# Masked sums of a sparse-pattern attention moved from GpSimd and ScalarE to VectorE, with the row-maximum chunks given new places in the order of work

## The chip, the cores and the metric

The kernel runs on one core of a Trainium2 chip. Time is device microseconds for one execution, the median of several. The engines named are TensorE (PE; PEld is its weight load), VectorE (DVE), ScalarE (ACT), GpSimd (POOL) and SyncE (SP), which issues all DMAs here.

## The reference, cut to what matters

Input x is 2 x 1024 x 128. A small feed-forward half step (int4-rounded weights plus a low-rank part) stands before and after a six-layer transformer; in each layer, with 16 heads of 8:

```python
smask = (np.bitwise_and(i[:, None], i[None, :]) == 0)      # 1024 x 1024
scores = einsum('bhqd,bhkd->bhqk', q, k) * scale
scores = scores * smask                                    # masked scores are 0, not -inf
a = softmax(scores, axis=-1)
att = einsum('bhqk,bhkd->bhqd', a, v) @ wo + bo
h = _ln(h + att, g1, be1)
h = _ln(h + gelu(h @ w1 + b1) @ w2 + b2, g2, be2)
```

Since a masked score is 0, it still has the weight exp(0 - rowmax). So with em = exp(-rowmax), the numerator gets em times (sum of all values minus sum of the allowed values), and the denominator gets em times the number of masked keys (nm). These two corrections are the "masked sums" that the change moves.

## The kernel before, in words

The two sequences ("halves of the batch", 0 and 1) alternate. The program is a row of phases; in a full phase one sequence (`cur`) has its attention, the other one (`tb`) has the tail of its layer (division by the denominator, output projection, layer norm, MLP, layer norm), and then its next layer's q, k, v (`nxt`). There are 14 phases: one that only prepares q, k, v, one with attention but no tail, ten full ones in a loop of five (two phases a turn), one with attention and tail but nothing next, and one last tail. Each of the engines runs through the same list `FLOW` of 78 steps per phase: step (u, c) is chunk c of 16 of head set u of 4, eight MLP steps `f1` stand at steps 11 to 18, and six `end` steps close it. The order on each engine is thus written out by hand, by the places `AT_...` and by tables; every engine is in order, and semaphores tie them.

For each chunk of 512 scores: TensorE makes scores in PSUM (`second_pass`, L748), ScalarE exponentiates them (`exp_scores`, `probs`, L1024), VectorE computes the low half of a bf16 split (`split_weights`, `plo`, L1511), and TensorE multiplies both halves by the values (`weigh`, L759 and L765, into `sums`).

The row maxima are found ahead of that in a pass of their own, for two head sets at a time ("half" s): 23 chunks c0 to c22, each a product on TensorE (`max_scores`, L729, into the two-buffered `s1`) and a reduction on VectorE (`reduce_max`, L1489 for c0 and c1 together, else L1492). When all 23 are done, VectorE negates (`negate_max`, `mneg`, L1500, one step later), TensorE turns (L794, two steps later), ScalarE copies (`mturn`, L1040), and in the third and fourth steps TensorE (L803) and ScalarE (`row_maxima`, `mrow`, L1049, two pieces) spread them; SP sends `mrow` into the queries (`maxima_rows`, L569). Half 1 of the present sequence runs early in the phase, half 0 of the next one late in it.

The queue of SP is in order too. In a phase it waits for `mrow` of half 1 and sends it (L569), then waits until all engines have passed step 33 (`clear`, `MARK`), and only then sends the spread queries (`xq`, L562) and the permuted keys (`km`, L606), for which c0 of half 0 waits.

```python
                if cur is not None:
                    maxima_rows(S, 1, 0)
                if prev is not None:
                    clear(Z, n)
                if nxt is not None:
                    sp.wait_ge(S.q4_done, 1)
                    maxima_queries(S, 0)
                    sp.wait_ge(S.k_perm, 1)
```

The masked sums: TensorE multiplies values by a mask (`masked_sums`, L816, two PSUM banks "c"); ScalarE subtracts them from their total (L1089, L1091, into `csum`) and makes em (L1083); GpSimd multiplies `csum` by em (L1248) and em by the count nm (L1253), and adds them to `den` and `num` of the first three head sets near the end of the phase (L1258, L1263). VectorE does the fourth set (L1519, L1525). Line numbers in this text are those of the kernel before.

Of the kernel before, what the change touches and what calls it, by code (L numbers as in the profile page):

```python
# [16 lines left out]
SETS = 4  # L17
# [139 lines left out]
def maxima(cur, nxt):  # L157

    places = {}
    if cur:  # L160
        for c in range(MAX_CHUNKS):
            places[1, c] = at(START_1) + STEPS_1 * c // MAX_CHUNKS
    if nxt:
        for c in range(MAX_CHUNKS):
            places[0, c] = at(START_0) + STEPS_0 * c // MAX_CHUNKS
    return places
# [57 lines left out]
def build(nc, x, wq, wk, wv, wo, w1, w2, acols, tcols, rows, lnf, fw, fbias, fa, fb,  # L224
          ident, masks, kextra, qrows, xrows, mrows, perm, mask7d, pos, nmask, x1d, out):
    with ExitStack() as ctx:
# [94 lines left out]
        class Signals:  # L321

            def __init__(self, tag):
# [31 lines left out]
                self.den_sum, self.num_sum = sem("den_sum" + tag), sem("num_sum" + tag)  # L355
                self.den_last, self.num_last = sem("den_last" + tag), sem("num_last" + tag)
                self.inverted, self.spread = sem("inverted" + tag), sem("spread" + tag)
                self.c_weighed, self.counted = sem("c_weighed" + tag), sem("counted" + tag)
# [277 lines left out]
        def _(pe):  # L636
# [41 lines left out]
            def run(ph, n):  # L678
# [278 lines left out]
        def _(act):  # L957
# [34 lines left out]
            def run(ph, n):  # L992
# [92 lines left out]
                def masked_sums(g):  # L1085

                    W.filled(act, ("c", g))
                    if g == 0:
                        act.copy(total[:], W.bank(("c", 0))[:, 0:1]).then_inc(S.total_ready, 1)  # L1089
# [12 lines left out]
                for i, place in enumerate(FLOW):  # L1102
# [4 lines left out]
                    if cur is not None:  # L1107
# [5 lines left out]
                        if i - at(AT_MASKED) in (0, 1):  # L1113
                            masked_sums(i - at(AT_MASKED))
# [64 lines left out]
        def _(pool):  # L1179
# [56 lines left out]
            def run(ph, n):  # L1236
# [5 lines left out]
                def weigh_c():  # L1242

                    pool.wait_ge(S.em_ready, 1)
                    done(pool.memset(em[:, 0:1], 0.0))  # L1245
                    W.freed(pool, ("c", 0))
                    W.freed(pool, ("c", 1))
                    pool.tensor_tensor(csum[:], csum[:], em[:], ALU.mult).then_inc(S.c_weighed, 1)  # L1248
                    pool.wait_ge(S.c_weighed, 1)

                def count_masked():

                    pool.tensor_tensor(em[:], em[:], nm[:], ALU.mult).then_inc(S.counted, 1)  # L1253
# [474 lines left out]
```

## Time and profile before

| what | value |
|---|---|
| median of 3 runs | 1636.02 us (1635.03 to 1638.57) |
| profiled execution | 1637.18 us, of which its span is 1635.4 us |
| TensorE busy, granted clock | 1275.5 us (78%), 0.891 of full on average |
| VectorE busy | 1277.1 us (78%) |
| ScalarE busy | 960.5 us (59%) |
| GpSimd busy | 441.1 us (27%) |
| one full phase | 123.6 to 129.6 us |

A full phase is about 126 us long, and the ten full ones are most of the time. Two engines are equally busy, and neither is full over the whole span, so the shares don't say what bounds it: each stretch of a phase has to be read by itself. The fourth part of the page (the chain of work that ended last) gives TensorE 46%, VectorE 30%, "issue" 9% and ScalarE 8%.

### The profile page before, as it was taken

The numbers are of one execution on the slowest core, as the hardware profiler recorded it, in microseconds if no ns is written. First come the engines' busy times: TensorE is split into PE (matmuls) and PEld (weight loads), VectorE is DVE, ScalarE is ACT, GpSimd is POOL, SyncE is SP. The second block draws the span as 40 slices with busy tenths as digits, with TensorE's granted clock in tenths as the row PEclk, the third lists the DMA queues.
The fourth block names the chain that finished last, engine by engine and source line by source line (L and its number), as shares of the span: only waits on it lengthen the run. The fifth ranks groups of instructions, "written<-read, shape, count | busy, mean of one in ns | idle before, by whom it ended". The sixth has DMA issues, their size and how long they took to land.

```text
span 1635.4 us, 30836 instructions
## 1 busy us (share of the span) xinstructions
PE 1275.5 (78%) x10950; PEld 955.3 (58%) x10950; DVE 1277.1 (78%) x2498; ACT 960.5 (59%) x1739; POOL 441.1 (27%) x638
## 2 busy tenths in 40 slices
PE   3588788888788788787887878878868878787774
PEld 2256665665665665656656656656656666565554
DVE  6789769769768868868968957977976986986875
ACT  5356556657557556656756646656646665665641
POOL 6301321321312312412312322132142132132424
PEclk8579789899799899979979979989989989988886
DMA  3333303304203112221130330330430330420000
GB/s 73 91 67 91 67 1 69 67 1 90 64 6 69 35 34 57 51 52 32 38 67 20 72 69 2 68 68 1 90 69 1 69 68 1 90 63 1 2 30 26
DMA packets 62339, 78.93 MB, mean 48 GB/s; under 512 B 10248, under 2 KB 49176, under 8 KB 57308
## 3 DMA queue, kind: packets, MB, share of 16 engines
q1 hardware_dynamic: 62176, 76.79, 21.2%
q8 instruction: 98, 1.61, 0.4%
q14 instruction: 65, 0.53, 0.1%
HBM read 11.36 MB, written 2.10 MB: 8 GB/s over the span
## 4 chain that ended last, share of the span: by engine, by line
PE 46%; DVE 30%; issue 9%; ACT 8%; DMA 4%; SPq 1%; POOL 0%; DVEq 0%; ACTq 0%; POOLq 0%
DVE plo L1511 10%; PE sums L765 7%; DVE mx L1492 6%; PE s L872 6%; PE s L748 5%; PE s L729 5%; PE work L882 5%; DMA km<-xn 3%; ACT probs L1024 3%; PE sums L759 3%; DVE stats L1356 2%; PE work L816 2%; PE work L844 2%; PE work L639 2%; PE work L830 2%
## 5 line engine op out<-in xcount | busy, mean ns | idle before, releaser
L1024 ACT ACTIVATE probs<-s 128x512 f32<-128x512 f32 (+1 forms) x768 | 437.8, 575 | 388.2 <-PE s L748 374.2
L1511 DVE TENSOR_TENSOR plo<-probs 128x512 bf16<-128x512 f32 (+1 forms) x768 | 547.0, 728 | 114.3 <-ACT probs L1024 90.4
L1492 DVE TENSOR_REDUCE mx<-s 128x1 f32<-128x512 f32 (+3 forms) x600 | 346.7, 593 | 138.0 <-PE s L729 132.7
L748 PE MATMUL s<-qs,ks 128*128 128x128 f16 (+4 forms) x1584 | 307.0, 280 | 61.6 <-ACT probs L1024 34.0
L729 PE MATMUL s<-km,xq 68*128 68x128 f16 (+5 forms) x1584 | 231.2, 254 | 87.8 <-DVE mx L1492 69.2
L765 PE MATMUL sums<-probs,vbh 128*96 128x128 bf16 (+4 forms) x2208 | 277.8, 240 | 9.8 <-ACT probs L1024 7.1
L765 PE MATMUL sums<-plo,vbh 128*96 128x128 bf16 (+4 forms) x2208 | 269.9, 237 | 0.0
L729 PEld LDWEIGHTS s<-km,xq 68*128 68x128 f16 x1584 | 123.7, 118 | 192.9 <-DVE mx L1492 112.9
L765 PEld LDWEIGHTS sums<-probs,vbh 128*96 128x96 bf16 x2208 | 196.2, 129 | 49.3 <-issue 20.1
L748 PEld LDWEIGHTS s<-qs,ks 128*128 128x128 f16 x1584 | 130.9, 102 | 114.9 <-ACT probs L1024 59.9
L765 PEld LDWEIGHTS sums<-plo,vbh 128*96 128x96 bf16 x2208 | 187.3, 128 | 2.0
L1193 POOL TENSOR_SCALAR rstd<-mv 128x4 f32<-128x4 f32 (+1 forms) x58 | 15.7, 270 | 571.8 <-DVE mv L1359 571.5
L1304 POOL COPY vbh<-v_hl 32x128 bf16<-32x128 bf16 x192 | 96.5, 503 | 218.5 <-issue 180.9
L872 PE MATMUL s<-ht,w_sb 128*128 128x512 f32 x192 | 111.9, 670 | 2.3 <-ACT ht L1056 1.8
L882 PE MATMUL work<-w_sb,hid 128*128 128x128 f32 x768 | 101.4, 275 | 0.0
L1245 POOL MEMSET em<- 128x1 f32 x12 | 1.2, 98 | 354.4 <-ACT em L1083 354.4
L639 PE MATMUL work<-ident_sb,xn 128*128 128x128 f32 x176 | 34.8, 331 | 76.1 <-DVE xn L1565 68.5
L1056 ACT ACTIVATE ht<-work,tcols_sb 128x512 f32<-128x512 f32 x44 | 34.1, 776 | 101.1 <-PE work L639 101.1
L882 PEld LDWEIGHTS work<-w_sb,hid 128*128 128x128 f32 x768 | 93.5, 192 | 0.0
L1194 POOL TENSOR_TENSOR rstd<-rstd,mhalf 128x4 f32<-128x4 f32 (+1 forms) x58 | 83.6, 1441 | 4.8
L1077 ACT ACTIVATE hid<-s,tcols_sb 128x512 f32<-128x512 f32 x96 | 65.2, 687 | 25.6 <-PE s L872 24.7
L1295 POOL COPY vbh<-v_hl 32x128 bf16<-32x128 bf16 x192 | 76.5, 398 | 13.0 <-POOL vbh L1295 2.0
(146 smaller groups left out, 1879.5 us busy)
## 6 DMA issues: line engine op xcount, KB each, us to landing
ks<-hid SPq DMA_DIRECT2D x96, 256.0 KB, 4.2
xq<-hid SPq DMA_DIRECT2D x48, 256.0 KB, 4.1
ks<-k4lo SPq DMA_DIRECT2D x48, 256.0 KB, 3.8
qs<-q_hl SPq DMA_DIRECT2D x144, 64.0 KB, 2.9
km<-xn SPq DMA_DIRECT2D x24, 128.0 KB, 4.9
w_sb<-in_w SPq DMA_DIRECT2D x12, 256.0 KB, 3.6
rows_sb<-in_rows SPq DMA_DIRECT2D x6, 256.0 KB, 3.8
h<-in_x SPq DMA_DIRECT2D x2, 512.0 KB, 4.7
```

Source lines behind the costliest of these rows:

```text
L639: last = pe.transpose(dst[:, i * P:(i + 1) * P], xn[:, 4 * g + i, :], ident_sb[:])
L729: mm = pe.matmul(o, xq[0:MROWS, f // GB, f % GB:8 * QM * GB:GB], rhs, start=True, stop=True)
L748: mm = pe.matmul(dst if f == 0 else packed(dst, f, 5), ks[:, u, f, :, :].rearrange("p i j -> p (i j)"), rhs, start=True, stop=True)
L765: mm = pe.matmul(queries(dst[:, g * BANK:(g + 1) * BANK], f & 15, 4), lhs, packed(part, f & 15, 4), start=False, stop=True, skip_group_che ...
L872: pe.matmul(s2[:, i % 2, :], w1_sb[:, c * P:(c + 1) * P], ht[:, tb * T + g * BANK:][:, 0:BANK], start=True, stop=True).then_inc(S.f1_ready, 1)
L882: mm = pe.matmul(W.bank(("f2", g))[:, i * P:(i + 1) * P], hid[:, c, t * P:(t + 1) * P], w2_sb[:, c, :], start=False, stop=(c == HC - 1), s ...
L1024: act.activation(probs[:, ph.buffer(n), 0:used], s2[:, c % 2, 0:used], ACT.Exp, scale=SCALE).then_inc(S.p_ready, 1)
L1194: ins = pool.tensor_tensor(rstd[:, b, t], rstd[:, b, t], mhalf[:, t], ALU.pow)
L1295: pool.tensor_copy(dst, src).then_inc(S.vb3, 1)
L1304: pool.tensor_copy(dst, src).then_inc(S.vb01_lo, 1)
L1492: ins = dve.tensor_reduce(mx[:, s, g:g + k], s1[:, c % 2, at:at + k * n].rearrange("p (k n) -> p k n", n=n), AX_X, ALU.max)
L1511: dve.tensor_tensor(plo[:, ph.buffer(n), 0:used], w, high, ALU.subtract).then_inc(S.lo_ready, 1)
```

## The change

The products and additions of the masked sums leave GpSimd; only the clearing of em's first column stays there. ScalarE keeps only the copy of the total. VectorE takes (sums - total) * em in one instruction for each bank straight from PSUM (`weigh_masked`, steps 50 and 51), em * nm (`count_masked`, step 53), the addition to `den` of three sets (ahead of its last wait), and one addition to `num` of all four sets in place of that of one. TensorE's masked products move from steps 45 and 46 to 49 and 50. The chunks of the row maxima get tables: half 1 stands at steps 8 to 30 where it stood at 6 to 28, and half 0 at 41 to 71 where it stood at 42 to 68.

```diff
-AT_MASKED, AT_EM, AT_WEIGH_C = (2, 5), (2, 8), (2, 11)
+AT_MASKED, AT_EM, AT_WEIGH_C, AT_COUNT = (2, 9), (2, 8), (2, 10), (2, 13)
-AT_ADD_DEN, AT_ADD_NUM = (3, 14), (3, 14)
-START_1, STEPS_1 = (0, 6), 23
-START_0, STEPS_0 = (2, 2), 28
+FIRST_1 = (8, 9, 10, 11, 12, 13, 14, 15, 16, 17, 18, 19, 20, 21, 22, 23, 24, 25, 26, 27, 28, 29, 30)
+FIRST_0 = (41, 42, 43, 45, 46, 47, 49, 50, 52, 53, 54, 56, 57, 59, 60, 61, 63, 64, 66, 67, 68, 70, 71)
...
-            places[1, c] = at(START_1) + STEPS_1 * c // MAX_CHUNKS
+            places[1, c] = FIRST_1[c]
...
-                    pe.wait_ge(Z.den_sum, 1)
-                    pe.wait_ge(Z.den_last, 1)
+                    pe.wait_ge(Z.den_last, 2)
...
-                        act.wait_ge(S.total_ready, 1)
-                    act.activation(csum[:, g * BANK:(g + 1) * BANK], W.bank(("c", g)), ACT.Identity,
-                                   bias=total[:], scale=-1.0).then_inc(W.free(("c", g)), 1)
...
-                    pool.tensor_tensor(csum[:], csum[:], em[:], ALU.mult).then_inc(S.c_weighed, 1)
...
-                    pool.tensor_tensor(em[:], em[:], nm[:], ALU.mult).then_inc(S.counted, 1)
...
-                    pool.tensor_tensor(den[0:96, :], den[0:96, :], em[0:96, :], ALU.add).then_inc(S.den_sum, 1)
...
-                    pool.tensor_tensor(num[0:96, cur, :], num[0:96, cur, :], csum[0:96, :], ALU.add).then_inc(S.num_sum, 1)
...
                     if u == SETS - 1:
+                        dve.wait_ge(S.den_evac, SETS - 1)
+                        dve.tensor_tensor(den[0:96, :], den[0:96, :], em[0:96, :], ALU.add).then_inc(S.den_last, 1)
                         dve.wait_ge(S.pv_done, SETS * CHUNKS)
-                        dve.wait_ge(S.counted, 1)
                         dve.tensor_tensor(den[r, :], sums[64:96, :], em[r, :], ALU.add).then_inc(S.den_last, 1)
...
-                        dve.tensor_tensor(num[r, cur, :], num[r, cur, :], csum[r, :], ALU.add).then_inc(S.num_last, 1)
+                        dve.tensor_tensor(num[:, cur, :], num[:, cur, :], csum[:], ALU.subtract).then_inc(S.num_last, 1)
+
+                def weigh_masked(g):
...
+                    W.filled(dve, key)
+                    c = slice(g * BANK, (g + 1) * BANK)
+                    dve.scalar_tensor_tensor(csum[:, c], W.bank(key), total[:], em[:, c],
+                                             ALU.subtract, ALU.mult).then_inc(W.free(key), 1)
+                    W.freed(dve, key)
+
+                def count_masked():
+
+                    dve.tensor_tensor(em[:], em[:], nm[:], ALU.mult).then_inc(S.counted, 1)
+                    dve.wait_ge(S.counted, 1)
```

In the fences below, which show the order of instructions, a row is a line, an operation, its output and inputs and the output's size; "x4" is four in a row. `probs` is the exponential, `q_hl` and `k_hl` the casts of the next layer's queries and keys, `xn<-k_hl` the permuted keys that `km` is sent from, `hid<-q_hl` the spread queries that `xq` is sent from. In the changed kernel, lines of ScalarE are 3 lower and those of VectorE about 31 lower.

ScalarE in a full phase before, from the exponential of step 30 to those of steps 33 to 38:

```order
L1024 ACTIVATE probs<-s2 128x512
L1040 COPY mturn<-s1 64x1024
L1008 ACTIVATE q_hl<-work,acols_sb 128x512
L1024 ACTIVATE probs<-s2 128x512
L1049 CAST mrow<-s1 64x512
L1008 ACTIVATE k_hl<-work,acols_sb 128x512
L1024 ACTIVATE probs<-s2 128x512
L1049 CAST mrow<-s1 64x512
L1008 ACTIVATE k_hl<-work,acols_sb 128x512
L1014 COPY xn<-k_hl 128x1024
L1024 ACTIVATE probs<-s2 128x512 x6
```

The same place on ScalarE in the changed kernel, from the exponential of step 30 (the cast of q_hl that stood behind `mturn` comes next) to those of steps 35 to 38:

```order
L1021 ACTIVATE probs<-s2 128x512
L1005 ACTIVATE q_hl<-work,acols_sb 128x512
L1021 ACTIVATE probs<-s2 128x512
L1005 ACTIVATE k_hl<-work,acols_sb 128x512
L1021 ACTIVATE probs<-s2 128x512
L1037 COPY mturn<-s1 64x1024
L1005 ACTIVATE k_hl<-work,acols_sb 128x512
L1011 COPY xn<-k_hl 128x1024
L1021 ACTIVATE probs<-s2 128x512
L1046 CAST mrow<-s1 64x512
L1021 ACTIVATE probs<-s2 128x512
L1046 CAST mrow<-s1 64x512
```

Both pieces of `mrow` now stand behind the second cast of k_hl, the copy of the permuted keys and one or two exponentials.

VectorE in a full phase before, from the addition of the first set's sums (step 28) to the spread of the queries (step 30):

```order
L1521 TENSOR_TENSOR num<-sums,num 32x1024
L1511 TENSOR_TENSOR plo<-probs 128x512
L1500 SCALAR_TENSOR_TENSOR mneg<-mx,masks_sb 128x64
L1454 ISA
L1457 SCALAR_TENSOR_TENSOR q_hl<-work,acols_sb,q_hl 128x512
L1511 TENSOR_TENSOR plo<-probs 128x512
L1457 SCALAR_TENSOR_TENSOR q_hl<-work,acols_sb,q_hl 128x512
L1465 TENSOR_SCALAR hid<-q_hl,masks_sb 128x16x64 x4
```

The same place on VectorE in the changed kernel, from behind that addition to `mneg` (the three forms 128x3, 128x6 and 128x1 are chunk c22):

```order
L1461 TENSOR_REDUCE mx<-s1 128x8
L1480 TENSOR_TENSOR plo<-probs 128x512
L1423 ISA
L1426 SCALAR_TENSOR_TENSOR q_hl<-work,acols_sb,q_hl 128x512
L1461 TENSOR_REDUCE mx<-s1 128x3
L1461 TENSOR_REDUCE mx<-s1 128x6
L1461 TENSOR_REDUCE mx<-s1 128x1
L1480 TENSOR_TENSOR plo<-probs 128x512
L1426 SCALAR_TENSOR_TENSOR q_hl<-work,acols_sb,q_hl 128x512
L1434 TENSOR_SCALAR hid<-q_hl,masks_sb 128x16x64 x4
L1480 TENSOR_TENSOR plo<-probs 128x512
L1469 SCALAR_TENSOR_TENSOR mneg<-mx,masks_sb 128x64
```

`mneg` stood ahead of both casts of q_hl and now stands behind them, the spread of the queries, the two last chunks and two more splits.

## Rows read from the trace of the kernel before

All timeline rows but the last group's are of one full phase, from 693 to 820 us.

**Rows 1.** The page: busy time, share of the span, instructions by engine.

```profile
PE 1275.5 (78%) x10950; PEld 955.3 (58%) x10950; DVE 1277.1 (78%) x2498; ACT 960.5 (59%) x1739; POOL 441.1 (27%) x638
```

**Rows 2.** Timeline, GpSimd and VectorE around em and csum: start, duration, engine, instruction.

```profile
784.91 2.37 POOL L1248 TENSOR_TENSOR csum<-csum,em 128x1024 f32<-128x1024 f32 x1
787.36 2.45 POOL L1253 TENSOR_TENSOR em<-em,nm 128x1024 f32<-128x1024 f32 x1
...
785.38 2.45 DVE L1511 TENSOR_TENSOR plo<-probs 128x512 bf16<-128x512 f32 x1
787.76 0.68 DVE L1492 TENSOR_REDUCE mx<-s 128x1 f32<-128x512 f32 x1
788.36 2.01 DVE L1511 TENSOR_TENSOR plo<-probs 128x512 bf16<-128x512 f32 x1
```

**Rows 3.** Stretches: busy of PE, PEld, DVE, ACT, POOL; granted clock, DMA.

```profile
715.50:722.30 6.80, 4.66 (x12) 2.01 (x13) 3.35 (x9) 3.32 (x8) 2.33 (x4) 0.50 0.00 0
...
788.00:812.00 24.00, 19.04 (x228) 15.76 (x229) 23.59 (x39) 15.96 (x34) 7.00 (x11) 1.00 0.01 2
```

**Rows 4.** Timeline of queue SP, TensorE, VectorE between half 1 and half 0.

```profile
763.99 1.30 SPq L569 DMA_DIRECT2D qs<-mrow  x2
...
767.81 1.36 SPq L562 DMA_DIRECT2D xq<-hid  x2
...
774.19 0.41 PE L729 MATMUL s<-km,xq 68*128 68x512 f16 x1 [0.74 <-DMA km<-xn]
...
775.73 1.23 DVE L1489 TENSOR_REDUCE mx<-s 128x1 f32<-128x1024 f32 x1 [0.79 <-PE s L729]
```

**Rows 5.** Timeline, VectorE and ScalarE from step 28 to 33.

```profile
756.00 1.20 DVE L1521 TENSOR_TENSOR num<-sums,num 32x1024 f32<-32x1024 f32 x1
757.96 0.22 DVE L1500 SCALAR_TENSOR_TENSOR mneg<-mx,masks_sb 128x64 f16<-128x64 f32 x1
761.14 1.67 DVE L1465 TENSOR_SCALAR hid<-q_hl,masks_sb 128x1024 f16<-128x1024 f16 x4 [0.26 <-DVE q_hl L1457]
...
758.51 1.01 ACT L1040 COPY mturn<-s 64x1024 f16<-64x1024 f16 x1 [0.20 <-PE s L794]
...
763.38 0.58 ACT L1049 CAST mrow<-s 64x512 f16<-64x512 f32 x1 [0.57 <-PE s L803]
764.08 0.69 ACT L1008 ACTIVATE k_hl<-work,acols_sb 128x512 f16<-128x512 f32 x1
764.80 1.95 ACT L1014 COPY xn<-k_hl 128x1024 f16<-128x1024 f16 x1
```

**Rows 6.** Groups by line and form: busy us, mean ns of one, idle before.

```profile
L1457 DVE SCALAR_TENSOR_TENSOR q_hl<-work,acols_sb,q_hl 128x512 f16<-128x512 f32 x24 | 18.0, 748 | 4.3 <-ACT q_hl L1008 4.1 <-DVE q_hl L1457 0.2
...
L1525 DVE TENSOR_TENSOR num<-num,csum 32x1024 f32<-32x1024 f32 x12 | 14.7, 1221 | 0.4
```

**Rows 7.** Timeline, the first layer norm.

```profile
708.55 1.23 DVE L1489 TENSOR_REDUCE mx<-s 128x1 f32<-128x1024 f32 x1 [1.24 <-PE s L729]
...
717.64 1.12 PE L639 MATMUL work<-ident_sb,xn 128*128 128x128 f32 x4 [3.87 <-DVE xn L1565]
```

**Rows 8.** Timeline of TensorE, the masked products (steps 45, 46), then products with values.

```profile
777.69 2.12 PE L816 MATMUL work<-mask,v_hl 128*128 128x512 bf16 x16
...
783.03 0.39 PE L765 MATMUL sums<-probs,vbh 128*96 128x256 bf16 x2
...
783.48 0.39 PE L765 MATMUL sums<-probs,vbh 128*96 128x256 bf16 x2
```

**Rows 9.** Timeline, the end of the phase.

```profile
813.78 0.30 DVE L1500 SCALAR_TENSOR_TENSOR mneg<-mx,masks_sb 128x64 f16<-128x64 f32 x1
...
817.75 1.29 SPq L569 DMA_DIRECT2D qs<-mrow  x2
...
819.90 0.38 PE L748 MATMUL s<-qs,ks 128*128 128x512 f16 x1 [1.38 <-DMA qs<-mrow]
```

**Rows 10.** Chain of work that ended last, in the last phase with attention.

```profile
1544.44 2.62 DVE plo L1511
```

More of the change, by code:

```diff
@@ L161, in maxima @@
         for c in range(MAX_CHUNKS):
[L162 removed]
+            places[1, c] = FIRST_1[c]
     if nxt:
         for c in range(MAX_CHUNKS):
[L165 removed]
+            places[0, c] = FIRST_0[c]
     return places
@@ L1083, in masked_weights, with masked_total @@
                     act.activation(em[:], mrow[:], ACT.Exp, scale=SCALE * MSCALE).then_inc(S.em_ready, 1)
[L1085 to L1089, printed above, removed]
-                        act.wait_ge(S.total_ready, 1)
-                    act.activation(csum[:, g * BANK:(g + 1) * BANK], W.bank(("c", g)), ACT.Identity,
-                                   bias=total[:], scale=-1.0).then_inc(W.free(("c", g)), 1)
+                def masked_total():
+                    W.filled(act, ("c", 0))
+                    act.copy(total[:], W.bank(("c", 0))[:, 0:1]).then_inc(S.total_ready, 1)
                 def take_values(g):
@@ L1112, in run @@
                             masked_weights()
-                        if i - at(AT_MASKED) in (0, 1):
-                            masked_sums(i - at(AT_MASKED))
+                        if place == AT_MASKED:
+                            masked_total()
                     for s in order:
@@ L1240, in run, with clear_first @@
                 steps[:] = [0, S.pool_step]
-                def weigh_c():
+                def clear_first():
                     pool.wait_ge(S.em_ready, 1)
-                    done(pool.memset(em[:, 0:1], 0.0))
-                    W.freed(pool, ("c", 0))
-                    W.freed(pool, ("c", 1))
-                    pool.tensor_tensor(csum[:], csum[:], em[:], ALU.mult).then_inc(S.c_weighed, 1)
-                    pool.wait_ge(S.c_weighed, 1)
-                def count_masked():
-                    pool.tensor_tensor(em[:], em[:], nm[:], ALU.mult).then_inc(S.counted, 1)
-                    pool.wait_ge(S.counted, 1)
-                def add_den():
-                    pool.wait_ge(S.den_evac, SETS - 1)
-                    pool.tensor_tensor(den[0:96, :], den[0:96, :], em[0:96, :], ALU.add).then_inc(S.den_sum, 1)
-                    pool.wait_ge(S.den_sum, 1)
-                def add_num():
-                    pool.wait_ge(S.num_evac, SETS - 1)
-                    pool.tensor_tensor(num[0:96, cur, :], num[0:96, cur, :], csum[0:96, :], ALU.add).then_inc(S.num_sum, 1)
-                    pool.wait_ge(S.num_sum, 1)
+                    pool.memset(em[:, 0:1], 0.0).then_inc(S.em_cleared, 1)
+                    pool.wait_ge(S.em_cleared, 1)
                 def norm(k, g):
@@ L1285, in run @@
                         if place == AT_WEIGH_C:
-                            weigh_c()
-                            count_masked()
-                        if place == AT_ADD_DEN:
-                            add_den()
-                        if place == AT_ADD_NUM:
-                            add_num()
+                            clear_first()
                         for j in value_moves(i, AT_PLACE_2):
@@ L1523, in take_sums @@
                         dve.wait_ge(S.num_evac, SETS)
-                        dve.wait_ge(S.c_weighed, 1)
-                        dve.tensor_tensor(num[r, cur, :], num[r, cur, :], csum[r, :], ALU.add).then_inc(S.num_last, 1)
+                        dve.tensor_tensor(num[:, cur, :], num[:, cur, :], csum[:], ALU.subtract).then_inc(S.num_last, 1)
+                def weigh_masked(g):
+                    key = ("c", g)
+                    if g == 0:
+                        dve.wait_ge(S.total_ready, 1)
+                        dve.wait_ge(S.em_cleared, 1)
+                    W.filled(dve, key)
[6 more added lines that the diff above has]
+                    dve.wait_ge(S.counted, 1)
                 def invert():
@@ L1591, in run @@
                                 take_sums(u)
+                        if i - at(AT_WEIGH_C) in (0, 1):
+                            weigh_masked(i - at(AT_WEIGH_C))
+                        if place == AT_COUNT:
+                            count_masked()
                     if tb is not None:
```

4 lines of the change are left out of this document (1 added, 3 removed).

## The prediction, on record before the run

> **What bounds the kernel now.** I read the page's totals first: TensorE and VectorE are both 78% busy [rows 1], so the bound changes from stretch to stretch and the shares alone decide nothing. Then I took one full phase (693 to 820 us) in the timeline. Three stretches matter. From 788 to 812 us VectorE is busy 23.59 of 24.0 us [rows 3]: there it is the bound, and each microsecond of VectorE work added or removed counts in full. Ahead of that, TensorE waits 0.74 us for `km` and VectorE then waits 0.79 us for TensorE's c1 [rows 4]: the start of the VectorE stretch hangs on when `km` lands. Third, in the first layer norm TensorE stands idle for 3.87 us until VectorE has the normalised rows [rows 7]: what stands ahead of that norm on VectorE is on the path too. GpSimd is 27% busy and bounds nothing by itself, but it does hold up VectorE: the split that starts at 785.38 takes 2.45 us and the one at 788.36 takes 2.01, each ending about when a GpSimd product ends (787.28 and 789.81), while a reduction between them, which reads PSUM, takes 0.68 [rows 2]. An undisturbed split starts some 0.6 after the operation before it and takes 0.68, as that reduction does.
>
> **The change, part by part, for one full phase.**
>
> 1. *Products of GpSimd gone.* Two stalls: 2.45 + 2.01 - 2 x 0.68 = 3.1 us of VectorE time in the stretch where it is the bound. The other two products (the additions) fall at the end of the phase, where VectorE is about to wait for the last sums; I count them at nothing. ScalarE loses two operations of 0.69 us; it has idle time there; nothing. Gain: -3.1.
>
> 2. *New work of VectorE.* Two products from PSUM: the trace has no such form, the nearest is the cast at 748 ns [rows 6], and with its own wait for completion behind it 0.85 us (bounds 0.6 to 1.0). The count: two SBUF operands of 1024 columns, as L1525 at 1221 ns [rows 6], 1.3 with its wait (bounds 1.2 to 1.4). Together 3.0. The addition to `den` (1.22) stands ahead of a wait for the sums and is hidden; if TensorE were done sooner it would cost 1.2. The addition to `num` costs what it did, since a column costs the same for 32 or 128 partitions. Cost: +3.0. So 1 and 2 cancel (-0.1).
>
> 3. *Half 1 of the maxima two steps later: first layer norm.* Before, the reductions of c1 (1.23 us [rows 7]), c2 and c3 (0.6 each) stand among the statistics and the norm; now c1 alone does, in step 9. That is 1.2 us less, of which I leave a third to waits for the splits' exponentials: -0.8 (bounds 0 to -1.2).
>
> 4. *Half 1: the mask row and `km`.* This is the large term. `mneg` is at 757.96, 1.96 us after the addition of the first sums starts at 756.00 [rows 5]. Now between the two stand: that addition 1.25, c21 0.6, a split 0.6, the cast of q 0.75 and its wait 0.23, c22 0.6, a split 0.6, the second cast and wait 1.0, the spread of the queries 1.6 (row of 761.14), a split 0.6, `mneg` 0.2: 8.0 us, so `mneg` is done near 764.0. TensorE turns it (0.25 and latency), ScalarE copies it until 765.45 (1.01). Behind that, in order, ScalarE has the cast of k 0.69, the permuted keys 1.95, an exponential 0.6, `mrow` 0.57, an exponential 0.6, `mrow` 0.57 [rows 5]: 765.45 + 5.0 = 770.4, where the second `mrow` ended at 763.96 before: 6.4 us later. SP sends `mrow` first and then waits for step 33: its L569 took 763.99 to 765.29, and L562 began at 767.81 [rows 4], so 2.5 us of the delay are covered. `xq` and `km` go out 3.9 us later, and `km` lands 3.9 us later. TensorE stands before c0 until then. Cover gone: +3.9 (bounds +2.5, if ScalarE gets by with less waiting, to +4.5). Late next: c1 and with it the whole VectorE stretch.
>
> 5. *Behind `km`.* c0 and c1 stand one step earlier than before, so more of TensorE's queue (sums of step 41, scores of step 42) comes behind the wait: +0.3. The masked products (2.12 us for the first bank [rows 8], half as many for the second) stood in steps 45 and 46, which have no `weigh`; in steps 49 and 50 they stand behind three of them, and c7 and the scores of step 51 are queued behind them. A `weigh` takes 0.45 (two passes of the bf16 split, from the start of one to that of the next [rows 8]), scores or a chunk 0.22. From the landing of `km`: the scores of step 47 wait for the exponential of step 45, which is behind two copies of sums on ScalarE, until 7.2; c5 until 7.8; two `weigh` 8.7; step 48 9.8; step 49 with two `weigh` 11.1; masked products 13.2; scores and c7 13.7. VectorE has added the sums of set 1 at 6.9 and then has nine operations of 0.6 before c7: 12.3. So it waits 1.4 us, and 0.4 one step later for the same reason: +1.8 (bounds 0 to 2.5). Together +2.1.
>
> 6. *The clock.* TensorE's idle time before c0 grows from 0.74 to some 4.9 us. The trace has an idle time of 3.87 us [rows 7], and around it the granted clock is 0.50 for 6.8 us (1.2 GHz), in which TensorE is busy 4.66 us [rows 3]; at 2.4 GHz that work is half as long, 2.3 us. If the same follows here, it hits the products on which c1 and the sums hang. I take +1.0 (bounds 0 to 2.3). The Trainium skill, "TensorE: Matmul & The Clock Gate", section "HAM oscillation — how this bites in real kernels", says that waits for a DMA repeated in every turn of a loop let the clock fall each time, so that the work behind them starts cold. By that rule the term would be the 2.3 of its upper bound; the row above bears it out for an idle time of another cause.
>
> 7. *The end.* `mneg` of half 0 comes behind the last two splits, about 1.0 us later than at 813.78, but ScalarE no longer holds the last exponential back behind `mturn`. From `mneg` to L569 it was 3.97 us, and the next phase's first product began 2.15 us later, waiting on it [rows 9]. I get 3.66 in place of 3.97, so +0.7 where the DMA is last, and -1.0 at the loop's turn, where TensorE's restart follows the last sums and those come earlier. Mean taken as 0 (bounds -1 to +1).
>
> Sum for a full phase: -0.1 - 0.8 + 3.9 + 2.1 + 1.0 + 0 = +6.1 us. Ten full phases: +61. The phase without a tail has no term 3: 6.9. The last phase with attention has no half 0 and no `km`; there four splits are stretched, one of them at 2.62 us on the chain [rows 10]: I take -3. Sum: +65. Against the profiled execution's 1637.2 (span 1635.4 and 1.8 around it) that is 1702; the median shown is 1.2 lower, so **1701 us**.
>
> **The rivals.**
>
> *The gate holds less.* `km` is late by 3.9, but slack swallows term 6 and the 1.8 of term 5: 6.1 - 2.8 = +3.3 a phase, 11 of them with 0.8 back for the first, -3: +34, 1670 us. For it: a VectorE stretch and a TensorE stretch that both have a little idle time absorb single waits. Against: VectorE has 0.4 us of idle time in 24 [rows 3].
>
> *Faster.* One mechanism: `mrow` is not late enough to hold SP's queue. It decides at 2.5 us: if the second `mrow` ends before about 766.4, L562 still goes out with step 33, and terms 4 and 6 vanish, as does the 0.3. If the masked products then find TensorE ahead of VectorE, -0.1 - 0.8 is left: -0.9 x 10 - 3 = -12, 1624 us. For it: ScalarE is only 59% busy. Against: the order, in which `mneg` stands behind the spread and `mrow` behind the permuted keys, gives 6.4.
>
> *The clock costs in full.* The half clock comes twice, at `km` and behind the idle time that follows, 2.3 each: +3.6 more a phase at most; I take +2.4: 1701 + 26 = 1727 us.
>
> *No difference* (the two large terms cancelled by something earlier): nothing in the profile speaks for it; kept at 5%.
>
> **Chances.** Forecast (1680 to 1718) 0.47; gate holds less (1650 to 1680) 0.23; faster 0.13; no difference 0.05; clock in full (over 1718) 0.12. The range of 8 in 10 leaves out the faster and unchanged cases and the far end of the last: 1655 to 1725. A measurement of this kernel tells differences over about 0.2% (3 us): faster 0.13, same 0.05, slower 0.82.
>
> **What would show it.** In the changed profile: splits at 0.68 near em and no long ones (step 1); the two new products near 0.75 and the count at 1.22 (2); less idle time before the first norm's transposes (3); L569 of half 1 right ahead of L562, with no wait for step 33 between them, and TensorE idle 4 to 5 us before c0 on `km` (4); VectorE waiting for c7 behind the masked products (5); clock 0.50 behind `km` (6). The prediction is wrong if L562 still waits for step 33: then the result is near or below the time of before.

## The result, and the profile after

The changed kernel takes 1735.98 us (median of four, 1735.38 to 1738.61) where the kernel before took 1637.3 us beside it: a ratio of 1.0606, 95% interval 1.0587 to 1.0626. The prediction was 1701 us with a range of 1655 to 1725. It is slower as forecast, by 99 us and not by 65, and outside the range.

The first part of the page of the changed kernel (busy time, share of the span, instructions), and of its fifth part the groups of VectorE that are new or shorter:

```profile
span 1734.1 us, 30780 instructions
PE 1319.7 (76%) x10950; PEld 974.2 (56%) x10950; DVE 1276.0 (74%) x2546; ACT 948.4 (55%) x1715; POOL 318.6 (18%) x590
...
L1480 DVE TENSOR_TENSOR plo<-probs 128x512 bf16<-128x512 f32 (+1 forms) x768 | 501.4, 666 | 160.3 <-ACT probs L1021 132.9 <-issue 14.3 <-PE sums L763 6.2
...
L1504 DVE SCALAR_TENSOR_TENSOR csum<-work,total,em 128x512 f32<-128x512 f32 x24 | 17.9, 745 | 0.0
...
L1510 DVE TENSOR_TENSOR em<-em,nm 128x1024 f32<-128x1024 f32 x12 | 14.6, 1219 | 0.0
...
```

VectorE is as busy as before [rows 1], within 1.1 us. The new work is there at the lengths foreseen (745 and 1219 ns). Since the span grew by 98.7 us, what was added is waiting. TensorE's busy time rose by 44 us with the same 10950 products, which means longer products: the granted clock is 0.865 on average, where it was 0.891.

The wait that answers to [rows 4] is in the row of SP (start, length) and of TensorE (in brackets the idle time before, and what ended it), in the full phase that begins at 734.44 us:

```profile
810.41 1.30 SPq L567 DMA_DIRECT2D qs<-mrow  x2
812.10 1.36 SPq L560 DMA_DIRECT2D xq<-hid  x2
813.50 1.18 SPq L604 DMA_DIRECT2D km<-xn  x1
```

```profile
814.05 0.38 PE L746 MATMUL s<-qs,ks 128*128 128x512 f16 x1
818.43 0.62 PE L727 MATMUL s<-km,xq 68*128 68x512 f16 x1 [4.00 <-DMA km<-xn]
818.84 0.63 PE L763 MATMUL sums<-probs,vbh 128*96 128x128 bf16 x4
```

SP sends `mrow`, and `xq` and `km` follow with no wait for step 33 between them. TensorE stands for 4.00 us on `km` where it stood for 0.74. Behind it a product of 512 columns takes 0.62 us where it took 0.41 [rows 4]. VectorE, which waited 0.79 us for c1 [rows 4], now waits 4.87, and later in the phase 1.45, 0.56 and 1.73 us more:

```profile
820.79 1.23 DVE L1458 TENSOR_REDUCE mx<-s 128x1 f32<-128x1024 f32 x1 [4.87 <-PE s L727]
...
825.59 0.69 DVE L1480 TENSOR_TENSOR plo<-probs 128x512 bf16<-128x512 f32 x1 [1.45 <-ACT probs L1021]
826.54 1.22 DVE L1491 TENSOR_TENSOR num<-sums,num 32x1024 f32<-32x1024 f32 x1 [0.27 <-ACT num L1027]
...
832.16 0.69 DVE L1480 TENSOR_TENSOR plo<-probs 128x512 bf16<-128x512 f32 x1 [0.56 <-ACT probs L1021]
...
836.02 0.69 DVE L1461 TENSOR_REDUCE mx<-s 128x1 f32<-128x512 f32 x1 [1.73 <-PE s L727]
```

To see where a phase loses its time I took the start of the same instruction in each of the ten full phases of each trace, counted from the phase's own start (the scores that TensorE makes just ahead of the tail's first products), and averaged. In the kernel before such a phase lasts 125.9 to 128.9 us. Differences to it, in us ("half 1 late alone" is the kernel of experiment 1 below, "half 1 early" of 2, "old places" of 3, "products at 45" of 5, "fillers" of 8):

| point of the phase | changed | half 1 late alone | half 1 early | old places | products at 45 | fillers |
|---|---|---|---|---|---|---|
| transposes of the first norm | -0.6 | -0.4 | +0.4 | +0.3 | +0.3 | -0.7 |
| second `mrow` of half 1 ends | +5.9 | +6.1 | +0.5 | 0 | +0.3 | +5.8 |
| c0 on TensorE | +3.9 | +4.3 | +0.5 | 0 | +0.3 | +3.9 |
| sums of set 1 added (`num`) | +7.4 | +5.8 | +1.9 | 0 | +0.3 | +5.3 |
| 56th split of 64 | +8.5 | +6.2 | +2.4 | +2.6 | +0.9 | +6.4 |
| `mneg` of half 0 | +10.4 | +6.2 | +4.4 | +2.6 | +0.9 | +8.4 |
| next phase starts | +9.2 | +7.1 | +3.3 | +3.1 | +1.1 | +7.4 |

A phase grew by 9.2 us where 6.1 were foreseen: 92 us in the ten. The stretch ahead of them grew by 6.0 (6.9 foreseen), and the last phase with attention, for which -3 was taken, by 0.8.

### The profile page after: what moved, and what is told of

Same layout as the page of the kernel before. It is cut to its first block, busy times and chain, and to the rows that moved or that the text cites. A ratio compares the mean times of both kernels' runs of the same rounds, so it can differ in the third digit from the quotient of the medians.

```text
span 1734.1 us, 30780 instructions
## 1 busy us (share of the span) xinstructions
PE 1319.7 (76%) x10950; PEld 974.2 (56%) x10950; DVE 1276.0 (74%) x2546; ACT 948.4 (55%) x1715; POOL 318.6 (18%) x590
## 4 chain that ended last, share of the span: by engine, by line
PE 41%; DVE 30%; ACT 13%; issue 9%; DMA 5%; SPq 2%; DVEq 0%; POOL 0%; ACTq 0%; POOLq 0%
DVE plo L1480 9%; PE sums L763 6%; DVE mx L1461 6%; PE s L869 5%; PE s L746 5%; PE work L879 5%; PE s L727 4%; ACT probs L1021 3%; DMA km<-xn 3%; PE sums L757 2%; DVE stats L1325 2%; PE work L827 2%; PE work L814 2%; PE work L637 2%; PE work L841 2%
## 5 line engine op out<-in xcount | busy, mean ns | idle before, releaser
L1480 DVE TENSOR_TENSOR plo<-probs 128x512 bf16<-128x512 f32 (+1 forms) x768 | 501.4, 666 | 160.3 <-ACT probs L1021 132.9
L746 PE MATMUL s<-qs,ks 128*128 128x128 f16 (+4 forms) x1584 | 316.7, 288 | 110.2 <-ACT probs L1021 66.9
L727 PE MATMUL s<-km,xq 68*128 68x128 f16 (+5 forms) x1584 | 239.0, 258 | 141.9 <-DVE mx L1461 55.9
L763 PE MATMUL sums<-plo,vbh 128*96 128x128 bf16 (+4 forms) x2208 | 275.1, 240 | 0.0
L763 PEld LDWEIGHTS sums<-probs,vbh 128*96 128x96 bf16 x2208 | 201.3, 131 | 46.8 <-issue 32.1
L841 PE MATMUL work<-ident_sb,ht 128*128 128x128 f32 x384 | 74.8, 276 | 0.1
L1187 POOL TENSOR_TENSOR rstd<-rstd,mhalf 128x4 f32<-128x4 f32 (+1 forms) x58 | 71.0, 1224 | 4.8
```

Of the source, the lines that this page charges most:

```text
L727: mm = pe.matmul(o, xq[0:MROWS, f // GB, f % GB:8 * QM * GB:GB], rhs, start=True, stop=True)
L746: mm = pe.matmul(dst if f == 0 else packed(dst, f, 5), ks[:, u, f, :, :].rearrange("p i j -> p (i j)"), rhs, start=True, stop=True)
L763: mm = pe.matmul(queries(dst[:, g * BANK:(g + 1) * BANK], f & 15, 4), lhs, packed(part, f & 15, 4), start=False, stop=True, skip_group_che ...
L841: pe.matmul(bank[:, t % 4 * P:(t % 4 + 1) * P], ht[:, (tb * TB + t) * P:][:, 0:P], ident_sb[:], start=first, stop=False, skip_group_check= ...
L1187: ins = pool.tensor_tensor(rstd[:, b, t], rstd[:, b, t], mhalf[:, t], ALU.pow)
L1480: dve.tensor_tensor(plo[:, ph.buffer(n), 0:used], w, high, ALU.subtract).then_inc(S.lo_ready, 1)
```

## The experiments

Times are medians; each ratio is to the kernel before, run beside it (1638.8 to 1640.0 us in the median), with its 95% interval. "Changed" is the kernel after.

**1. Half 1 late, and nothing else.** From the kernel before:

```diff
-START_1, STEPS_1 = (0, 6), 23
+START_1, STEPS_1 = (0, 8), 23
```

> The kernel before with one number changed: half 1 of the row maxima at steps 8 to 30 in place of 6 to 28. GpSimd keeps its products, half 0 and the masked products stay where they were. Theory (the late mask row holds SP's queue, km lands 3.9 us late, TensorE idles over 4 us and its clock falls): 6 to 8 us more a full phase, 1700 to 1720 us. Rival (the loss comes from VectorE's new work and the masked products in steps 49 and 50): within 10 us of the kernel before.

Measured: 1710.78 us, 1.0435 (1.0415 to 1.0456). One number, with no masked sum touched, gives 72 us, as expected; by the same yardstick the whole change is 97 us (1736.0 against some 1639). The wait stands in the same place:

```profile
808.60 0.62 PE L729 MATMUL s<-km,xq 68*128 68x512 f16 x1 [3.42 <-DMA km<-xn]
```

**2. The changed kernel with half 1 in its old places.**

```diff
-FIRST_1 = (8, 9, 10, 11, 12, 13, 14, 15, 16, 17, 18, 19, 20, 21, 22, 23, 24, 25, 26, 27, 28, 29, 30)
+FIRST_1 = tuple(range(6, 29))
```

> The changed kernel with half 1 of the row maxima back at steps 6 to 28; all else as changed. Theory (mask row holds SP's queue): L560 waits for step 33 again, TensorE idles about 0.7 to 2 us before c0, 1635 to 1665 us. Rival (VectorE's new work and the masked products): still above 1700 us.

Measured: 1675.75 us, 1.0224 (1.0203 to 1.0245). That is far below the rival, but 11 us above the range expected: more is left than was thought, and the next experiments look for it. The same two steps are worth 60 us seen from this side. c0 is back at +0.5 us.

**3. The changed kernel with both halves in their old places.**

```diff
-FIRST_1 = (8, 9, 10, ..., 30)
-FIRST_0 = (41, 42, 43, 45, ..., 70, 71)
+FIRST_1 = tuple(range(6, 29))
+FIRST_0 = (42, 43, 44, 45, 46, 48, 49, 50, 51, 52, 54, 55, 56, 57, 59, 60, 61, 62, 63, 65, 66, 67, 68)
```

> The changed kernel with both halves of the row maxima at their old steps (6 to 28 and 42 to 68): only the move of the masked sums to VectorE and of TensorE's masked products to steps 49 and 50 is left. Theory: the stalls saved and VectorE's new work cancel, the masked products cost 0 to 1.8 us a phase: 1625 to 1660 us. Rival (the new work is what costs): above 1690 us.

Measured: 1668.24 us, 1.0175 (1.0139 to 1.0211), above what was expected. Moving the masked sums still costs 29 us with all maxima in place. VectorE shows where, in two waits for the product of a maxima chunk, around the masked products of steps 49 and 50 (TensorE's row is the first bank of them):

```profile
790.66 0.69 DVE L1461 TENSOR_REDUCE mx<-s 128x1 f32<-128x512 f32 x1 [0.60 <-PE s L727]
791.27 0.68 DVE L1480 TENSOR_TENSOR plo<-probs 128x512 bf16<-128x512 f32 x1
791.35 2.12 PE L814 MATMUL work<-mask,v_hl 128*128 128x512 bf16 x16
793.95 0.69 DVE L1461 TENSOR_REDUCE mx<-s 128x1 f32<-128x512 f32 x1 [2.00 <-PE s L727]
```

**4. The changed kernel with `xq` and `km` sent ahead of the mask row.** In SP's program the call that sends `mrow` goes behind `km` (in a phase with nothing next, behind the wait for step 33):

```diff
-                if cur is not None:
-                    maxima_rows(S, 1, 0)
...
+                    if cur is not None:
+                        maxima_rows(S, 1, 0)
```

> The changed kernel with SP's queue turned round in phases that prepare a next layer: wait for step 33, then xq and km, and the mask row of half 1 behind them. Nothing is left out. Theory: km goes out with step 33 as before, TensorE idles less than 2 us before c0, the clock stays up there, and 4 to 7 us a full phase come back: 1665 to 1695 us; the mask row, now last, may hold the scores of step 40 a little. Rival (queue order beside the point): within 10 us of 1736.

Measured: 1710.37 us, 1.0429 (1.0402 to 1.0456): 26 us back, less than expected (41 to 71). The wait changed its name. TensorE no longer stands on `km` but on the mask row, one instruction earlier, since the scores of the next head sets need it:

```profile
802.65 0.38 PE L748 MATMUL s<-qs,ks 128*128 128x512 f16 x1 [3.00 <-DMA qs<-mrow]
```

So neither of the two orders of the queue repairs this: the row itself is late.

**5. The masked products back in steps 45 and 46, maxima in their old places.** Experiment 3 with one more edit:

```diff
-AT_MASKED, AT_EM, AT_WEIGH_C, AT_COUNT = (2, 9), (2, 8), (2, 10), (2, 13)
+AT_MASKED, AT_EM, AT_WEIGH_C, AT_COUNT = (2, 5), (2, 8), (2, 10), (2, 13)
```

> The changed kernel with both halves' maxima chunks in their old places, and TensorE's masked products back in steps 45 and 46; VectorE's three operations stay in steps 50, 51 and 53. Theory (the masked products in steps 49 and 50 hold c7 and the scores of step 51 back, and VectorE waits 0.60 and 2.00 us for them in the kernel with the old places alone, 1668.2 us): these two waits go, and what remains is the new VectorE work against the stalls of the splits. 1.3 to 2.0 us less in each of 11 phases: 1646 to 1654 us. Rival (the place of the masked products is indifferent, the two waits only stand where another one would): 1665 to 1671 us. Rival (the move to VectorE costs nothing by itself, as terms 1 and 2 of the prediction say, and all of the +29 was the masked products' place): 1636 to 1642 us.

Measured: 1645.98 us, 1.0045 (1.0025 to 1.0064). The place of the masked products cost 22 us here; the work on VectorE by itself, against the stalls that it removes, costs 7.

**6. The same edit in the changed kernel.**

> The changed kernel with TensorE's masked products back in steps 45 and 46, all else as changed. Theory (term 5 of the prediction: in steps 49 and 50 they make VectorE wait for c7): 1.0 to 1.8 us a phase less, 1716 to 1726 us. Rival (with half 1 late VectorE waits for other things in this stretch already, and the place of the masked products adds nothing): 1732 to 1740 us. Rival (behind the late km the masked products in steps 45 and 46 stand in the way of the sums and scores that wait there, so the later place was a gain): above 1740 us.

Measured: 1706.69 us, 1.0409 (1.0386 to 1.0431), 29 us below the changed kernel and 9 below what was expected. The late half 1 did not hide this cost. In the ten full phases of the two traces the difference is 2.4 us each.

**7. The count out of the full stretch.** Experiment 5, with em times nm at step 70:

```diff
-AT_MASKED, AT_EM, AT_WEIGH_C, AT_COUNT = (2, 5), (2, 8), (2, 10), (2, 13)
+AT_MASKED, AT_EM, AT_WEIGH_C, AT_COUNT = (2, 5), (2, 8), (2, 10), (3, 14)
```

> As the kernel with old places and the masked products in steps 45 and 46, and in addition the count (em times nm, 1.22 us) from step 53 to step 70, where VectorE waits for the exponential anyway. Theory (VectorE's work counts in full only in the stretch of steps 44 to 62; behind it VectorE has idle time of over 1.2 us): 1.2 us less in each of 11 phases, 13 us less than the kernel without this edit, 1620 to 1641 us. If it comes out below 1630 it beats the kernel before. Rival (VectorE is full up to the last split, or its idle time behind step 62 belongs to the path by the sums): within 4 us of the kernel without this edit.

Measured: 1628.17 us, 0.9928 (0.9902 to 0.9954). **This version is faster than both kernels**, than the one before by 11 us (0.7%): a small gain, but its interval lies below 1. It gained 18 us on experiment 5. VectorE at the end of its phase, where the kernel before had an idle time of 1.75 us:

```profile
806.33 0.68 DVE L1480 TENSOR_TENSOR plo<-probs 128x512 bf16<-128x512 f32 x1
806.93 1.31 DVE L1510 TENSOR_TENSOR em<-em,nm 128x1024 f32<-128x1024 f32 x1
808.79 0.26 DVE L1480 TENSOR_TENSOR plo<-probs 128x96 bf16<-128x96 f32 x1 [0.55 <-ACT probs L1021]
808.96 1.22 DVE L1487 TENSOR_TENSOR den<-den,em 96x1024 f32<-96x1024 f32 x1
```

The count lies in the wait for the last exponential, and 0.55 us of that wait are still left. The 18 us are more than a count of 1.25 us in each of some eleven phases. The trace says why. The stretch from the addition of set 1's sums to the 56th split lasts 26.5 us in seven of the ten full phases and 27.25 in the other three, with the same instructions; the three are those in which the granted clock fell on the way. Here are one of the three and one of the seven, then the same stretch in experiment 5 and in the kernel before (windows of the trace; columns: the window and its length, busy time of TensorE, its weight load, VectorE, ScalarE and GpSimd, granted clock, DMA share, GB/s):

```profile
771.85:799.10 27.25, 24.84 (x230) 19.92 (x227) 26.12 (x41) 18.30 (x34) 0.66 (x3) 0.94 0.20 42
262.34:288.86 26.52, 23.27 (x230) 18.65 (x227) 25.95 (x42) 18.31 (x34) 0.66 (x3) 1.00 0.20 43
```
```profile
785.54:814.04 28.50, 24.85 (x230) 19.94 (x227) 27.34 (x42) 18.31 (x34) 0.67 (x3) 0.94 0.19 40
```
```profile
778.78:806.91 28.13, 23.63 (x230) 18.72 (x227) 27.33 (x39) 19.49 (x36) 5.49 (x5) 1.00 0.20 41
```

So one fall of the clock costs 0.74 us here. In the kernel before it falls in this stretch in none of the ten phases, in experiment 5 in all ten, and in this one in three: 1.25 for the count and seven tenths of 0.74 make the 1.8 us a phase by which this kernel's phases are shorter. What goes ahead of the fall in experiment 5 is that TensorE waits for VectorE while that does the count, 1.99 us in each of the ten phases, where its waits in the kernel before are 1.08 us at most:

```profile
800.43 0.41 PE L727 MATMUL s<-km,xq 68*128 68x256 f16 x2 [1.99 <-DVE mx L1461]
803.23 0.63 PE L746 MATMUL s<-qs,ks 128*128 128x512 f16 x1
804.66 0.69 DVE L1480 TENSOR_TENSOR plo<-probs 128x512 bf16<-128x512 f32 x1 [0.53 <-ACT probs L1021]
```

The scores then take 0.63 us in place of 0.38, their exponential is late, and VectorE waits for it. That this wait lets the clock fall is argued and not shown: in the three phases of this kernel it fell behind waits of 0.90 and 0.73 us, which the seven others have too.

**8. Fillers ahead of `km`.** The changed kernel, with 14 products of TensorE in step 41 whose result nothing uses:

```diff
-FILL = (..., 0, 0, 0, 0, 3, 0, 1, ...)
+FILL = (..., 0, 14, 0, 0, 3, 0, 1, ...)
```

> The changed kernel with 14 more filler products on TensorE ahead of step 41, so that it is busy for most of the 4.2 us in which it waits for km; nothing else is changed. Their result is used by nothing. Theory (the clock: the idle time ahead of c0 lets it fall to 1.2 GHz, and the products behind it, on which c1 and the sums of set 1 hang, take longer; 10.6 us more of each phase pass at 1.2 GHz than before): the granted clock stays up behind km and 1.5 to 2.5 us a phase come back: 1711 to 1721 us. Rival (the clock is only a sign of the waiting, the queue behind km costs what it costs at either clock): 1732 to 1740 us with a higher granted clock. Rival (the fillers reach beyond the landing of km, or slow the sums of step 40): above 1740 us.

Measured: 1719.57 us, 1.0490 (1.0468 to 1.0513). The kernel does more work and is 16 us faster than the changed one. c0 starts at the same time in both (+3.9 us in the table), so `km` is as late as ever; what changed is TensorE behind it:

```profile
808.13 3.20 PE L688 MATMUL sums<-mask 128*32 128x512 bf16 x14
811.26 0.39 PE L746 MATMUL s<-qs,ks 128*128 128x512 f16 x1
812.51 0.41 PE L727 MATMUL s<-km,xq 68*128 68x512 f16 x1 [0.86 <-DMA km<-xn]
```

The stretch from c0 to the addition of the sums of set 1, with TensorE's granted clock third from the end (columns as above). First the kernel before, then the one of experiment 1, the changed kernel, and the one with fillers:

```profile
774.19:778.78 4.59, 4.50 (x37) 2.73 (x38) 3.77 (x6) 2.32 (x4) 0.00 (x0) 1.00 0.82 173
```
```profile
808.60:815.26 6.66, 6.66 (x33) 3.46 (x34) 3.11 (x5) 2.24 (x4) 0.00 (x0) 0.55 0.86 185
```
```profile
818.43:826.54 8.11, 7.71 (x40) 4.13 (x40) 3.81 (x5) 2.80 (x5) 0.00 (x0) 0.63 0.89 188
```
```profile
812.51:818.52 6.01, 5.17 (x40) 2.68 (x40) 4.35 (x7) 2.81 (x5) 0.00 (x0) 1.00 0.85 177
```

The four form a square. With c0 in its old place the stretch takes 4.59 us at full clock and 6.66 with the clock down (+2.07); with c0 a step earlier it takes 6.01 and 8.11 (+2.10). So the clock costs 2.1 us up to this point, and the earlier place 1.4. These are single phases. Averaged over the ten, the stretch is 4.59, 6.07, 8.15 and 6.00 us: with c0 early the clock costs 2.15, with c0 in its old place only 1.5, since there every second phase takes 5.3 to 5.8 us at a clock near 0.7. Of the 2.15, 1.85 us reach the end of the phase (9.22 less 7.37, the last row of the table unrounded).

**9. The new places of half 0 in the kernel before**, half 1 and the masked sums untouched:

```diff
-START_0, STEPS_0 = (2, 2), 28
+FIRST_0 = (41, 42, 43, 45, 46, 47, 49, 50, 52, 53, 54, 56, 57, 59, 60, 61, 63, 64, 66, 67, 68, 70, 71)
```

> The kernel before with the changed kernel's table for half 0 alone (41 to 71 in place of 42 to 68); half 1 and the masked sums as before. The prediction took the end of the phase as 0 (term 7, bounds -1 to +1 us a phase) and 0.3 for c0 and c1 a step earlier. The difference of two kernels that are the changed one with half 1 early, one with the new and one with the old places of half 0, is 7.5 us, 0.7 a phase. Theory (mneg of half 0 behind the last two splits makes the mask row and the next phase later by some 0.7 us): 1641 to 1648 us. Rival (the prediction's 0): 1633 to 1641 us. Rival (more even spread of the chunks gives VectorE's stretch room): below 1633 us.

Measured: 1684.12 us, 1.0272 (1.0246 to 1.0299): 45 us, far above the theory and both rivals. (The traced execution is the fastest of the six, 1676.08 us.) VectorE and GpSimd at the end of a phase of it:

```profile
829.14 1.78 DVE L1511 TENSOR_TENSOR plo<-probs 128x96 bf16<-128x96 f32 x1
830.84 0.21 DVE L1500 SCALAR_TENSOR_TENSOR mneg<-mx,masks_sb 128x64 f16<-128x64 f32 x1
```
```profile
827.99 2.81 POOL L1258 TENSOR_TENSOR den<-den,em 96x1024 f32<-96x1024 f32 x1
```

The split of 96 columns takes 1.78 us and ends 0.1 us behind GpSimd's addition to `den` (830.80); in experiment 7 its like takes 0.26. In the kernel before that addition began only behind `mneg` (814.92 against 813.78 us). The later table puts `mneg` behind the stretched split: from the 56th split to `mneg` it is 10.4 us where it was 6.9, and of these 3.5 us the stretched split makes 1.5. The Trainium skill, "Trainium Architecture — The Big Picture", section "What this means for kernel authors", says that VectorE and GpSimd share a port pair and hold it as an exclusive lock, not as a split of bandwidth; these rows agree.

**10. The same places without GpSimd's products**: experiment 5 with the new table of half 0.

> The changed kernel with half 1 in its old places and the masked products in steps 45 and 46; half 0 keeps its new places (41 to 71). It stands between two kernels already timed: with the old places of half 0 it is the one of 1646.0 us, with the masked products in steps 49 and 50 it is the one of 1675.8 us. If the costs of half 0's places (45 us by themselves in the kernel before) and of the masked products' place (22 us) add up, this one is near 1654 us, and half 0's places cost only 8. If they overlap (both make VectorE late in the same stretch, and the later one hides the other), half 0's places cost 25 to 45 us here too: 1671 to 1691 us.

Measured: 1645.53 us, 1.0042 (1.0024 to 1.0059), below either expectation, and the same as with the old places (1645.98). So half 0's table costs 45 us beside GpSimd's masked sums and nothing once they have left. (All four operations of GpSimd left at once; the rows above show one of them, the addition to `den`, in the way of `mneg`, and the share of each was not measured.) The same split and `mneg` here:

```profile
814.39 0.24 DVE L1480 TENSOR_TENSOR plo<-probs 128x96 bf16<-128x96 f32 x1
814.56 0.21 DVE L1469 SCALAR_TENSOR_TENSOR mneg<-mx,masks_sb 128x64 f16<-128x64 f32 x1
```

The early c0 still makes the sums of set 1 late (+1.9 us), but the 56th split is at +0.3: fewer maxima stand in the full stretch, and VectorE catches up.

**11. Only the later part of half 0's table**, in the kernel before:

```diff
-START_0, STEPS_0 = (2, 2), 28
+FIRST_0 = (42, 43, 44, 45, 46, 48, 49, 50, 52, 53, 54, 56, 57, 59, 60, 61, 63, 64, 66, 67, 68, 70, 71)
```

> The kernel before with only the later part of half 0's new table: the chunks up to c7 stand where they stood (steps 42 to 50), those behind it where the changed kernel has them (52 to 71). All of the new table costs 45 us. Its trace shows two losses: the sums of set 1 come 1.5 us a phase later, since c0 and c1 stand a step earlier and TensorE's queue behind c0 waits for km, and the negation of the maxima comes 3.5 us later than the splits ahead of it would make it, since it stands behind the last split, which waits for its exponential. Theory (both count): the first loss is gone, 15 us less, 1665 to 1675 us. Rival (the end is all of it): 1678 to 1688 us. Rival (the end costs nothing, as term 7 of the prediction has it): 1636 to 1645 us.

Measured: 1663.88 us, 1.0154 (1.0132 to 1.0177). By the medians, about 24 of the 45 us are the end and 20 the early c0, 5 more than expected. The split is rough: the two traced executions are only 8 us apart (1676.08 and 1667.86), 0.4 us a full phase. The trace has the sums of set 1 at +0.5 us and `mneg` of half 0 at +3.6.

**12. c0 to c4 one step later**, in the kernel of experiment 7:

```diff
-FIRST_0 = (42, 43, 44, 45, 46, 48, ...
+FIRST_0 = (43, 44, 45, 46, 47, 48, ...
```

> The kernel with the count in step 70 (1628.2 us), with the chunks c0 to c4 of half 0 one step later (43 to 47), so that TensorE has a step of sums and scores to do while km is on its way. Theory (c0 one step earlier cost about 1.4 us a phase up to the sums of set 1; the 0.75 us for which TensorE waits for km are regained in the other direction): 0.4 to 0.8 us a phase less, 1619 to 1624 us. Rival (the chunks ahead of em crowd into VectorE's full stretch and the gain is given back there): 1625 to 1632 us. Rival (they push the last maxima or the sums back): above 1632 us.

Measured: 1634.12 us (1627.82 to 1642.71), 0.9964 (0.9945 to 0.9983), above the 1619 to 1624 expected. No gain over experiment 7; the medians say a loss of 6 us. TensorE's wait for `km` is gone (0.01 us), and the sums of set 1 are 0.9 us earlier than there. TensorE then waits 1.10 us for VectorE instead, and by the 56th split the lead has turned into a lag of 0.3:

```profile
774.30 0.41 PE L727 MATMUL s<-km,xq 68*128 68x512 f16 x1 [1.10 <-DVE mx L1458]
```

## Why the prediction was wrong in size

Experiments 5, 10 and 2 lie on one path from the kernel before to the changed one, each a single edit from the next. The prediction's terms stand beside it, per full phase (ten of them, from the traces):

| edit | terms | predicted | measured | timed medians |
|---|---|---|---|---|
| masked sums to VectorE | 1, 2 | -0.1 | +1.1 | 1638.8 to 1646.0 |
| new places of half 0 | 5 (early c0), 7 | +0.3 | +0.1 | 1646.0 to 1645.5 |
| masked products to 49, 50 | 5 (the rest) | +1.8 | +2.1 | 1645.5 to 1675.8 |
| half 1 two steps later | 3, 4, 6 | +4.1 | +5.9 | 1675.8 to 1736.0 |
| sum | | +6.1 | +9.2 | |

The misses are the first row (1.2 us) and the last (1.8). In the last the mechanism is as foreseen and its sizes are not; in the first a wait and a fall of the clock are missing from the forecast. The medians of the third row differ by 30 us, of which the ten phases hold 21; the other 9 lie ahead of them and behind them and were not taken apart.

- **Terms 1 and 2 (-0.1, measured +1.1): mis-sized, as a cost was left out.** The pieces were priced rightly. The stalls are gone, and each product costs 0.78 from its start to the next instruction; the count costs 1.25. Without the count that is -3.1 + 1.56 = -1.5 for the stretch from the addition of set 1's sums to the 56th split, and experiment 7 has 26.5 us at full clock where the kernel before has 28.13: -1.6. The step that failed is "counts in full" for the count: while VectorE does it, TensorE waits 1.99 us, behind that the clock falls in every phase, and VectorE gets an exponential 0.53 us late. In the phase that I took the stretch is 28.50 us, +0.4 in place of the -0.3 that the pieces give. Term 6 charged the clock at `km` and nowhere else. Of the 1.2 us that were missed, 0.3 lie ahead of c0, and I have not found their cause; some 0.9 lie in this stretch, 0.74 of them by the price of a fall (experiment 7). In two of the ten phases the stretch took 29.65 us, and why is open.
- **Term 3 (-0.8): right.** -0.6 in the changed kernel, and +0.4 when half 1 is early again.
- **Term 4 (+3.9, less 0.8): the mechanism was right in each of its steps, the size was 0.8 us short.** The second `mrow` was to be 6.4 - 0.8 = 5.6 us later from the phase's start and is 5.9. c0 was to be 3.1 later and is 3.9. The phase that I worked from gives 2.9, close to the forecast. Of the two phases in a turn of the loop it is the one with less delay: the mean of its kind is 2.8, of the other kind 4.9. One phase stood for ten, and it was not a fair one.
- **Term 5.** The masked products cost 2.1 us where 1.8 was worked out: right. (The stretch up to the 56th split is 28.14 us with them in steps 49 and 50 in the seven phases of experiment 2 in which the clock stays up, and 26.39 without: 1.75.) The early c0 was mis-sized at 0.3 us: it is 1.4 up to the sums of set 1. It did little harm, since VectorE catches up behind it (experiment 10).
- **Term 6 (+1.0): mis-sized.** I took a point inside bounds of 0 to 2.3 without a reason for it; the clock cost 2.15 up to the sums of set 1, and the fillers gave 1.85 back at the end of the phase. That is near the upper bound. The Trainium skill's rule on waits for a DMA in every turn of a loop ("TensorE: Matmul & The Clock Gate", section "HAM oscillation — how this bites in real kernels") spoke for that bound, and here the traces agree with it.
- **Term 7 (0).** Half 0's table costs nothing only because GpSimd's masked sums left with it. The prediction treated the two as separate and did not see that the one was the condition of the other (45 us by itself). That this 0 came out is luck.
- **The last phase with attention (-3).** It grew by 0.8 us. This term missed by nearly 4 us, and no experiment was made on it.

The rival "the clock costs in full" was the nearest with its 1727 us, in part by luck. It has the half clock twice, at `km` and behind that. The trace shows the second fall too: in eight of the ten phases the stretch behind the sums of set 1 takes 29.4 to 29.5 us with the clock at 0.94, and in the two others, where the clock was at 0.50 all the way up to those sums, 28.1:

```profile
826.54:856.00 29.46, 24.43 (x226) 19.32 (x226) 25.94 (x41) 18.89 (x35) 0.67 (x3) 0.94 0.07 14
955.52:963.85 8.33, 8.33 (x40) 4.18 (x40) 3.81 (x6) 2.81 (x5) 0.00 (x0) 0.50 0.92 189
963.85:991.98 28.13, 23.71 (x228) 18.76 (x226) 25.75 (x40) 18.89 (x35) 0.67 (x3) 0.99 0.16 41
```

But with half 1 early a fall stands there in three of ten phases as well, and with the fillers in seven, so not all of it belongs to `km`. The other part of the miss, the later `km` of every second phase, this rival does not have. That the gate would hold less, or that `mrow` would not be late enough, fell with experiments 1 and 2. The range was too narrow at its upper end, because each of the terms was given its middle and nearly all misses went one way. The path is told by differences of single edits and closes at 97 us (1638.8 to 1736.0), but its steps are not independent: half 0's table shows how much one depends on another.

## What to carry to other kernels

Work that is moved onto a full engine belongs where that engine waits, not where its input becomes ready: the same operations gave 1646 us in the full stretch and 1628 us with one of them 17 steps later. An in-order DMA queue turns a late small transfer into a late large one, and turning the queue round only moved the wait here, where both are needed at nearly the same time. Price a new idle time of TensorE with the slower products behind it as well, also one of 2 us that work on another engine makes, and read more than one phase before multiplying by ten.

## What the hardware showed that was not expected

- Fourteen products whose result nobody reads kept the granted clock at 1.00 through the wait for `km` and made the kernel 16 us faster; without them the stretch behind the wait ran at 0.63 and took 8.11 us in place of 6.01.
- The clock does not fall in every phase alike. In experiment 7 it fell in three of ten phases of the same instructions, which took 27.25 us in place of 26.5.
- A split of 96 columns took 1.78 us, seven times its length of 0.24 to 0.26, beside one GpSimd addition of 2.81 us, and ended 0.1 us behind it. The two stretched splits of 512 columns [rows 2] ended 0.55 us behind GpSimd's products. What a split pays is thus the rest of GpSimd's instruction, and a short one pays as much as a long one.
- A product from PSUM with a scalar taken from memory (scalar_tensor_tensor, 512 columns) took 745 ns, as much as the cast of 748 ns that stood for it [rows 6].
